# Four graph layers on one core: the second operand of the one-hot comparisons, from a scalar per partition to a broadcast tensor

## The chip, the cores and the metric

The kernel runs on one core of a Trainium2 chip. The metric is the device time of one execution in microseconds (us); the kernel before takes 8948.86 us, the median of 3 runs (8947.07 to 8952.6). One more execution was profiled: it took 8924.39 us, of which the trace spans 8922.5 us.

In the profile PE is TensorE's matmuls and PEld its weight loads, DVE is VectorE, ACT is ScalarE, POOL is GpSimd, and SP is SyncE. A q behind a name (SPq, DVEq) is that engine's sequencer or queue.

## The reference

Four graph layers run one after the other on 6250 nodes of 128 features. The 206250 edges (source, destination) are sorted by destination. Each layer fetches a row of the source node for every edge and sums weighted rows by destination:

```python
edge_index = jnp.stack([src, dst])
x = _layernorm(x + L0(x, src, dst))            # e = [h[src], h[dst]]; a_k = exp(relu(e @ W_att_k)), k = 1..3
                                               # segment sums of a_k and of messages, by dst
x = _layernorm(x + L1(x, edge_index))          # scores = leaky_relu(a_src[src] + a_dst[dst]); softmax over dst
                                               # agg = segment_sum(h[src] * weights, dst)
x = _layernorm(x + L2(x, src, dst, etype, norm))
    # seg = etype * n_nodes + dst
    # agg = segment_sum(h[src] * norm, seg, 32 * n_nodes).reshape(32, n_nodes, 128)
    # node_repr = einsum('rnd,rdf->nf', agg, einsum('rb,bdf->rdf', w_comp, weight)) + h @ loop_weight
x = _layernorm(x + L3(x, edge_index, edge_weight))   # norm = w * dinv[src] * dinv[dst]
                                               # out = segment_sum((x @ W)[src] * norm, dst); batch norm; relu
```

## The kernel before, in words

The sorted edges are cut into 1612 tiles of 128 edges, one edge on each partition. Destinations are cut into blocks of 16 nodes and windows of 32. A pair is a tile and a block that occurs in it; four pairs make a group, and there are 501 groups (502 in the third layer, which wants an even number). Each layer has a gather stage (`attention_edges`, `softmax_edges`, `relation_edges`, `convolution_edges`, called stages 0 to 3 here) and a dense stage behind it that turns the sums into the next layer's input. All engines meet between stages.

**The gathers.** In a gather stage GpSimd does nothing but `gather_rows` (line 907): 1596 indirect DMAs one after another, each of which fetches the 128 source rows of one tile into one of 32 buffers. The numbers of the rows lie in SBUF, in one column of `src_all`. The remaining 16 tiles are fetched row by row from SyncE (`RowByRow`). `pace_gathers`, on SyncE, waits for each group of four gathers to land and then says so by `rows_ready`. It also frees the buffers (`slot_free`) once the groups of pairs that read them are done. GpSimd waits for `slot_free` once in four gathers.

**The work on a group** runs on the other engines, each with its program written out in a fixed order. In stages 0 and 1, for group m, ScalarE copies the score terms that came with the rows (`take_terms`), TensorE multiplies `turned.buf` with the destinations' terms and adds the former (line 1122 or 1599, then line 1125 or 1602, into `zps`), VectorE adds the parts of the scores (line 1160 or 1631), ScalarE takes the exponential, VectorE multiplies the one-hot columns by it (line 1168 or 1659), and TensorE sums the rows by destination (line 1138 or 1616). VectorE adds the result to the accumulator in SBUF (`add_up`, line 981, four adds a group, whose second input lies in PSUM).

**The turned one-hot columns.** `Turned.make` (line 1021) builds them two groups ahead: ScalarE's queue spreads the relative destinations of four pairs over 32 partitions (`RelRows`, [32, 512], bf16), and VectorE compares each with its partition's number `lane` ([P, 1], fp32). The result is bf16. Its order on VectorE in stage 0 is: one-hot by edge (line 1151), scores (1160), turned one-hot (1021), `add_up` of the group before (981), weights (1168). In stage 1 it is: scores (1631), one-hot (1648), weighted one-hot (1652), leaky relu (1640), turned one-hot (1021), `add_up` (981), weights (1659).

**The relations.** In stage 2 `type_one_hot` (line 2038) compares the edge types of four pairs, spread over 128 partitions (`types`, [128, 128], fp32), with `rel_id` ([128, 1], fp32: 0 to 31 four times over). The result, bf16, is TensorE's moving operand for the coefficients (line 1998). On VectorE it stands behind the product of line 2075 ([128, 512], fp32, both inputs in SBUF) and ahead of the adds of line 2052 (second input in PSUM).

Of the kernel before, what the change touches and what calls it, by code (L numbers as in the profile page):

```python
# [28 lines left out]
ALU = mybir.AluOpType  # L29
# [3 lines left out]
P = 128  # L33
# [3 lines left out]
WIN = 32  # L37
# [3 lines left out]
GRP = 4  # L41
# [22 lines left out]
RELS, BASES = 32, 8  # L64
# [8 lines left out]
def bcast_mid(ap, n):  # L73

    return ap.unsqueeze(1).to_broadcast([ap.shape[0], n, ap.shape[1]])


def bcast_last(ap, n):

    return ap.unsqueeze(2).to_broadcast([ap.shape[0], ap.shape[1], n])  # L80
# [20 lines left out]
def at_least(eng, sem, value):  # L101

    if not isinstance(value, int) or value > 0:
        eng.wait_ge(sem, value)
# [7 lines left out]
def on(ins, sem, value):  # L112

    if not isinstance(value, int) or value > 0:
        ins.wait_op(sem, value, "sem-ge")
    return ins
# [636 lines left out]
def window_slice(table, window, width, count=1):  # L753

    cols = table[:, bass.ds(window * width, width * count)]
    return cols if count == 1 else cols.rearrange("p (w c) -> p w c", c=width)


def group(i, m):

    return m if i is None else i * 8 + m


def fours(i, m):

    return m // 4 if i is None else i * 2 + m // 4


def halves(i, m):

    return m // 2 if i is None else i * 4 + m // 2


def plus(eng, n, c):

    return n + c if isinstance(n, int) else eng.to_reg(n + c)


def each_group(eng, first=FIRST):


    def run(step):
        for m in range(first):
            step(None, m)
        with eng.Fori(0, TURNS) as i:
            for m in range(first, first + 8):
                step(i, m)
    return run
# [9 lines left out]
def split_in_three(v, then, exact, parts):  # L798


    for k in range(3):
        then(v.tensor_copy(parts[:, k], exact))
        if k < 2:
            then(v.tensor_tensor(exact, exact, parts[:, k], ALU.subtract))
# [203 lines left out]
class Turned:  # L1008
# [7 lines left out]
    def make(self, v, i, m):  # L1016

        n = group(i, m)
        two_ago = plus(v, n, -1)
        v.wait_ge(self.rel.landed[m % 4], fours(i, m) * 16 + 16)  # L1020
        on(v.tensor_scalar(self.buf[:, m % 2, :], self.rel.rows[:, m % 4, :], self.sh.lane[0:WIN, 0:1], None,
                           op0=ALU.is_equal), self.z_mm, two_ago).then_inc(self.hotT_ok, 1)


def attention_edges(nc, sh, w):
# [871 lines left out]
def relation_edges(nc, sh, w):  # L1897
# [3 lines left out]
    with ExitStack() as ctx:  # L1901
# [6 lines left out]
        types, type_hot = sb("types2", [GRP * RELS, 4, P]), sb("type_hot", [GRP * RELS, 2, P], BF16)  # L1908
        rel_id = sb("rel_id", [GRP * RELS, 1])
# [12 lines left out]
        type_ok, coef_mm, coef_ok, s_ready = sem("type_ok"), sem("coef_mm"), sem("coef_ok"), sem("s_ready")  # L1922
# [107 lines left out]
        @block.vector  # L2030
        def _(v):
            blocks = Table(v, nc, "l2_block", sh.block_all, BLOCKS - 1)

            def type_one_hot(i, m):

                two_ago = plus(v, group(i, m), -1)
                v.wait_ge(types_in[m % 4], fours(i, m) * 16 + 16)
                on(v.tensor_scalar(type_hot[:, m % 2], types[:, m % 4, :], rel_id[:, 0:1], None,
                                   op0=ALU.is_equal), coef_mm, two_ago).then_inc(type_ok, 1)

            def add_blocks(i, m):

                n = group(i, m)
                into = blocks.of(m)
                done, before = plus(v, halves(i, m), 1), plus(v, n, 0)
                last = plus(v, n, 1)
                for u, window in enumerate(into):
                    to = window_slice(sh.acc, window, HALF)
                    if u == 0:
                        at_least(v, added[GRP - 1], before)  # L2050
                    at = HALF * (GRP * (m % 2) + u)
                    ins = v.tensor_tensor(to, to, summed_ps[:, m // 2 % 2, at:at + HALF], ALU.add)
                    if u == 0:
                        on(ins, summed, done)
                    else:
                        on(ins, added[u - 1], last)
                    ins.then_inc(added[u], 1)

            def weigh(i, m):

                n, b = group(i, m), m % 2
                tiles = bass.ds(n * GRP, GRP)
                now, before, two_ago = (plus(v, n, k) for k in (1, 0, -1))
                on(v.tensor_tensor(one_hot[:], bcast_last(sh.rel_half[:, tiles], HALF),
                                   bcast_mid(sh.iota[:, 0:HALF], GRP), ALU.is_equal),
                   s_ready, before).then_inc(hot_ok, 1)
                on(v.tensor_reduce(plain[:], coef_ps[:].rearrange("p (s k) -> p k s", s=3), axis=AX.X, op=ALU.add),  # L2067
                   coef_mm, now).then_inc(plain_ok, 1)
                at_least(v, s_ready, before)
                on(v.tensor_tensor(coef[:], plain[:].rearrange("p (u k) -> p u k", k=BASES),  # L2070
                                   bcast_last(n_all[:, tiles], BASES), ALU.mult),
                   plain_ok, now).then_inc(coef_ok, 1)
                at_least(v, based, two_ago)
                v.wait_ge(hot_ok, now)
                on(v.tensor_tensor(S[:, b], one_hot[:].unsqueeze(2).to_broadcast([P, GRP, BASES, HALF]),
                                   coef[:].unsqueeze(3).to_broadcast([P, GRP, BASES, HALF]), ALU.mult),
                   coef_ok, now).then_inc(s_ready, 1)

            v.memset(comp[:], 0.0).then_inc(comp_zero, 1)
            v.wait_ge(rel_ok, GRP)  # L2080
            v.wait_ge(params, PARAMS)
            split = Chain(v, split_ok)
            split_in_three(v, split.then, comp[:], comp_parts[:])
            v.sem_inc(parts_ok, 1)
            type_one_hot(None, 0)

            @each_group(v, EVEN_FIRST)
            def _(i, m):
                weigh(i, m)
                type_one_hot(i, m + 1)  # L2090
                if not (i is None and m < 4):
                    add_blocks(i, m - 4)
                if m % 4 == 3:
                    blocks.load(i, m - 3)
            for n in range(EVEN_GROUPS - 4, EVEN_GROUPS):
                if n % 4 == 0:
                    blocks.load(None, n)
                add_blocks(None, n)
# [458 lines left out]
```

## Time and profile before

| | before |
|---|---|
| runs | 8948.86 us median (8947.07 to 8952.6) |
| profiled execution | 8924.39 us, span 8922.5 us |
| PE busy | 5047.6 us (57%) |
| PEld busy | 4094.2 us (46%) |
| DVE busy | 4682.0 us (52%) |
| ACT busy | 1897.8 us (21%) |
| POOL busy | 6194.4 us (69%) |
| HBM | 64 GB/s over the span |

A share of busy time says how much of the span an engine executed. GpSimd's gathers leave a fixed gap behind each, which isn't counted as busy, so its 69% is a lower mark of how occupied it is. The page's chain of waits is cut off at the last stage, since the stages' barriers hide what came before; for the gather stages the waits and the windows tell more. All four gather stages are found in the span by the first and last gather of each.

### The profile page before, as it was taken

The numbers are of one execution on the slowest core, as the hardware profiler recorded it, in microseconds if no ns is written. First come the engines' busy times: TensorE is split into PE (matmuls) and PEld (weight loads), VectorE is DVE, ScalarE is ACT, GpSimd is POOL, SyncE is SP. The second block draws the span as 40 slices with busy tenths as digits, with TensorE's granted clock in tenths as the row PEclk, the third lists the DMA queues.
The fourth block names the chain that finished last, engine by engine and source line by source line (L and its number), as shares of the span: only waits on it lengthen the run. The fifth ranks groups of instructions, "written<-read, shape, count | busy, mean of one in ns | idle before, by whom it ended". The sixth has DMA issues, their size and how long they took to land. (4 is left out here: it accounts for less than half of the span.)

```text
span 8922.5 us, 197473 instructions
## 1 busy us (share of the span) xinstructions
PE 5047.6 (57%) x27621; PEld 4094.2 (46%) x27622; DVE 4682.0 (52%) x17833; ACT 1897.8 (21%) x9775; POOL 6194.4 (69%) x6466
## 2 busy tenths in 40 slices
PE   4666666666756666656526666666664444444443
PEld 3555555555644444444426556665653222222222
DVE  5555555555455555555555555555554444444445
ACT  1222222222122222222234444444430000000000
POOL 2777777777177777777637777777755777777772
PEclk6555555555755555555568888788875555555555
DMA  4222222222122222222232222222222222222222
GB/s 123 64 64 64 64 64 64 64 64 60 54 65 65 65 65 65 65 65 65 60 80 68 68 68 68 68 68 68 68 72 64 53 53 53 53 53 53 53 53 75
DMA packets 433625, 577.64 MB, mean 65 GB/s; under 512 B 135535, under 2 KB 322417, under 8 KB 432565
## 3 DMA queue, kind: packets, MB, share of 16 engines
q0 software_dynamic: 206144, 439.44, 20.6%
q10 hardware_dynamic: 135531, 79.84, 3.0%
q1 hardware_dynamic: 91598, 55.33, 2.4%
q14 instruction: 335, 2.74, 0.1%
q8 instruction: 17, 0.28, 0.0%
HBM read 541.06 MB, written 33.08 MB: 64 GB/s over the span
## 5 line engine op out<-in xcount | busy, mean ns | idle before, releaser
L907 POOL DMA_INDIRECT rows<-table_rows,src_all x3192 | 3028.8, 949 | 984.9 <-issue 972.7
L907 POOL DMA_INDIRECT rows<-table,src_all x1596 | 1534.6, 962 | 573.4 <-issue 486.3
L907 POOL DMA_INDIRECT rows<-x,src_all x1596 | 1558.3, 976 | 486.5 <-issue 486.5
L981 DVE TENSOR_TENSOR acc<-acc,out 128x129 f32 (+2 forms) x6012 | 1687.8, 281 | 164.4 <-PE out L2316 0.8
L2316 PE MATMUL out<-rows,S 128*32 x4008 | 920.9, 409 | 1095.4 <-SPq L968 1058.1
L2316 PEld LDWEIGHTS out<-rows,S 128*32 128x32 f32 x4008 | 564.6, 157 | 1451.7 <-issue 1327.7
L2022 PE MATMUL per_base<-S,still 128*128 128x128 f32 x4016 | 669.3, 319 | 740.0 <-issue 489.5
L1616 PE MATMUL out<-rows,S 128*64 x4008 | 981.6, 425 | 164.4 <-DVE S L1659 105.6
L1138 PE MATMUL out<-rows,S 128*128 x4008 | 1011.0, 431 | 111.0 <-DVE S L1168 64.9
L2022 PEld LDWEIGHTS per_base<-S,still 128*128 128x128 f32 x4016 | 586.8, 225 | 808.1 <-issue 664.0
L1138 PEld LDWEIGHTS out<-rows,S 128*128 128x128 f32 x4008 | 870.8, 320 | 154.2 <-issue 152.6
L1616 PEld LDWEIGHTS out<-rows,S 128*64 128x64 f32 x4008 | 784.3, 222 | 207.5 <-issue 206.1
L1970 ACT COPY still<-rows 128x128 f32 x2016 | 507.0, 298 | 1164.6 <-SPq L968 991.3
L2331 DVE TENSOR_TENSOR one_hot<-rel_all,iota 128x128 f32<-128x128 f32 (+1 forms) x502 | 145.7, 290 | 1110.5 <-PE out L2316 1089.5
L2006 PE MATMUL summed_ps<-T,w_base 128*128 128x128 f32 x4016 | 695.8, 345 | 0.8 <-ACT T L1985 0.8
L2006 PEld LDWEIGHTS summed_ps<-T,w_base 128*128 128x128 f32 x4016 | 657.6, 256 | 10.0 <-ACT T L1985 1.0
L2067 DVE TENSOR_REDUCE plain<-coef_ps 128x32 f32<-128x96 f32 x502 | 128.8, 257 | 753.9 <-PE coef_ps L1998 689.7
L1086 ACT COPY terms_of<-rows 128x9 bf16 x2012 | 270.9, 200 | 1097.5 <-SPq L968 988.8
L2417 ACT ACTIVATE own<-y (+1 forms) x7 | 6.7, 951 | 2082.7 <-DVEq L2460 2082.7
L1565 ACT COPY terms_of<-rows 128x3 bf16 x2012 | 264.3, 196 | 844.4 <-SPq L968 738.2
L1160 DVE TENSOR_REDUCE z<-zps 128x12 f32<-128x36 f32 x502 | 97.4, 194 | 648.8 <-PE zps L1125 638.4
L1631 DVE TENSOR_REDUCE z_all<-zps 128x12 f32 (+1 forms) x502 | 85.1, 170 | 650.3 <-PE zps L1602 636.7
(320 smaller groups left out, 5681.1 us busy)
## 6 DMA issues: line engine op xcount, KB each, us to landing
rows<-table_rows,src_all POOLq DMA_INDIRECT x3192
rows<-table SPq DMA_DIRECT2D x2048, 0.5 KB
rows<-table_rows SPq DMA_DIRECT2D x2048, 0.5 KB
rows<-x SPq DMA_DIRECT2D x2048, 0.5 KB
rows<-table_rows SPq DMA_DIRECT2D x2048, 0.5 KB
types<-types_tiled ACTq DMA_DIRECT2D x506, 64.0 KB
l_rel_rows<-rel_tiled ACTq DMA_DIRECT2D x1010, 32.0 KB
rows<-table,src_all POOLq DMA_INDIRECT x1596
```

What stands on the lines that cost most here:

```text
L907: pool.indirect_dma_start(out=rows[:, t % RING, :], out_offset=None, in_=table[:, :], in_offset=bass.IndirectOffsetOnAxis(ap=sh.src_all[:, ...
L981: ins = v.tensor_tensor(to, to, out[0:rows, m % 2, u, 0:width], ALU.add)
L1086: ins = act.copy(terms_of[:, b, u, :], flat_bf[:, bass.ds(slot * (2 * TROW) + 2 * (D + 1), 9)])
L1138: mm = pe.matmul(out[:, b, u, 0:AROW], S[:, b, u].rearrange("p k d -> p (k d)"), flat[:, bass.ds(slot * TROW, AROW)], start=True, stop=True)
L1565: ins = act.copy(terms_of[:, b, u, :], flat_bf[:, bass.ds(slot * (2 * TROW) + 2 * (D + 1), 3)])
L1616: mm = pe.matmul(out[0:2 * WIN, b, u, 0:AROW], S[:, b, u].rearrange("p k d -> p (k d)"), flat[:, bass.ds(slot * TROW, AROW)], start=True, ...
L1970: ins = act.copy(still[:, b, u, :], flat[:, bass.ds(slot * D, D)])
L2006: mm = pe.matmul(summed_ps[:, b, 0:2 * GRP * HALF], w_base[:, k, :], T[:, b, k].rearrange("p g u d -> p (g u d)"), start=k == 0, stop=k == ...
L2022: mm = pe.matmul(per_base[:, b, u, :], still[:, b, u, :], S[:, b, u].rearrange("p k d -> p (k d)"), start=True, stop=True)
L2067: on(v.tensor_reduce(plain[:], coef_ps[:].rearrange("p (s k) -> p k s", s=3), axis=AX.X, op=ALU.add), coef_mm, now).then_inc(plain_ok, 1)
L2316: mm = pe.matmul(out[0:WIN, b, u, 0:D], S[:, b, u, :], flat[:, bass.ds(slot * D, D)], start=True, stop=True)
L2331: on(v.tensor_tensor(one_hot[:, b], bcast_last(sh.rel_all[:, tiles], WIN), bcast_mid(sh.iota[:], GRP), ALU.is_equal), summed, two_ago).the ...
```

## The change

Both comparisons keep their inputs, their output, their place and their wait. The form changes: before, the instruction is a `tensor_scalar` with one tensor and a scalar per partition; now it is a `tensor_tensor` whose second tensor is the same [P, 1] column, read again and again with a step of 0. Line 1021 is executed 1006 times in stages 0 and 1, line 2038 503 times in stage 2. No instruction moves or is added on any engine: the listing of each engine's program before and after differs in these two forms alone (and in line numbers, which grow by one from line 1022 and by two from line 2040 on).

```diff
@@ -1018,8 +1018,9 @@
         n = group(i, m)
         two_ago = plus(v, n, -1)
         v.wait_ge(self.rel.landed[m % 4], fours(i, m) * 16 + 16)
-        on(v.tensor_scalar(self.buf[:, m % 2, :], self.rel.rows[:, m % 4, :], self.sh.lane[0:WIN, 0:1], None,
-                           op0=ALU.is_equal), self.z_mm, two_ago).then_inc(self.hotT_ok, 1)
+        on(v.tensor_tensor(self.buf[:, m % 2, :], self.rel.rows[:, m % 4, :],
+                           self.sh.lane[0:WIN, 0:1].to_broadcast([WIN, GRP * P]), ALU.is_equal),
+           self.z_mm, two_ago).then_inc(self.hotT_ok, 1)
@@ -2035,8 +2036,9 @@
                 two_ago = plus(v, group(i, m), -1)
                 v.wait_ge(types_in[m % 4], fours(i, m) * 16 + 16)
-                on(v.tensor_scalar(type_hot[:, m % 2], types[:, m % 4, :], rel_id[:, 0:1], None,
-                                   op0=ALU.is_equal), coef_mm, two_ago).then_inc(type_ok, 1)
+                on(v.tensor_tensor(type_hot[:, m % 2], types[:, m % 4, :],
+                                   rel_id[:, 0:1].to_broadcast([GRP * RELS, P]), ALU.is_equal),
+                   coef_mm, two_ago).then_inc(type_ok, 1)
```

## Rows read from the trace of the kernel before

**Rows 1.** Windows from first to last gather of stages 0 to 3.

```profile
core 0: us, PE busy (x) PEld busy (x) DVE busy (x) ACT busy (x) POOL busy (x), PEclk, DMA share, GB/s
193.60:2214.50 2020.90, 1226.35 (x6470) 1026.03 (x6470) 1176.87 (x3977) 486.74 (x2989) 1534.55 (x1596) 0.53 0.28 64
2441.00:4442.00 2001.00, 1199.38 (x6470) 946.77 (x6470) 1161.33 (x4975) 411.03 (x2491) 1514.66 (x1596) 0.51 0.28 65
4590.00:6635.00 2045.00, 1307.09 (x8451) 1230.33 (x8451) 1063.08 (x4478) 844.64 (x3980) 1558.27 (x1596) 0.81 0.26 68
6768.00:8768.40 2000.40, 915.42 (x3984) 560.92 (x3984) 831.60 (x2990) 0.00 (x0) 1514.09 (x1596) 0.54 0.20 54
```

**Rows 2.** GpSimd's gathers by tensor: duration ns min/median/max, then its waits.

```profile
L907 POOL DMA_INDIRECT rows<-table_rows,src_all x3192: 940/944/1188, 2441.0 to 8767.4; - x200
L907 POOL DMA_INDIRECT rows<-table,src_all x1596: 938/944/1326, 193.6 to 2213.6; - x200
L907 POOL DMA_INDIRECT rows<-x,src_all x1596: 940/944/1467, 4590.1 to 6633.7; - x200
...
POOL rows L907 <- issue: 1945.5, 6382, 0.3
```

**Rows 3.** VectorE's groups by form: count, busy us, mean ns, idle before.

```profile
L981 DVE TENSOR_TENSOR acc<-acc,out 128x129 f32 x2004 | 577.8, 288 | 52.9 <-issue 0.3
L981 DVE TENSOR_TENSOR acc<-acc,out 32x128 f32 x2004 | 552.5, 276 | 59.5 <-PE out L2316 0.8 <-DVE acc L981 0.4
L1021 DVE TENSOR_SCALAR l_hotT<-l_rel_rows,lane 32x512 bf16<-32x512 bf16 x1006 | 366.4, 364 | 5.3 <-DMA l_slot_wide<-slot_wide 4.9
L2075 DVE TENSOR_TENSOR S<-one_hot,coef 128x512 f32<-128x512 f32 x502 | 347.7, 693 | 17.2
L2334 DVE TENSOR_TENSOR S<-one_hot,w_all 128x128 f32<-128x128 f32 x502 | 146.7, 292 | 17.3 <-DVE one_hot L2331 0.2
L2038 DVE TENSOR_SCALAR type_hot<-types,rel_id 128x128 bf16<-128x128 f32 x503 | 143.3, 285 | 0.1
```

**Rows 4.** Timeline of stage 2: start us, length us; L2075 begins ahead of a gather.

```profile
4640.74 0.69 DVE L2075 TENSOR_TENSOR S<-one_hot,coef 128x512 f32<-128x512 f32 x1
4640.80 1.45 POOL L907 DMA_INDIRECT rows<-x,src_all  x1 [0.30 <-issue]
...
4646.26 0.76 DVE L2075 TENSOR_TENSOR S<-one_hot,coef 128x512 f32<-128x512 f32 x1
4646.30 0.94 POOL L907 DMA_INDIRECT rows<-x,src_all  x1 [0.30 <-issue]
...
5502.39 0.69 DVE L2075 TENSOR_TENSOR S<-one_hot,coef 128x512 f32<-128x512 f32 x1
5502.88 1.01 POOL L907 DMA_INDIRECT rows<-x,src_all  x1 [0.30 <-issue]
5503.00 0.28 DVE L2038 TENSOR_SCALAR type_hot<-types,rel_id 128x128 bf16<-128x128 f32 x1
```

**Rows 5.** Timeline of stage 0: L1021 and L981 against the gathers.

```profile
554.87 0.39 DVE L1021 TENSOR_SCALAR l_hotT<-l_rel_rows,lane 32x512 bf16<-32x512 bf16 x1
554.94 0.95 POOL L907 DMA_INDIRECT rows<-table,src_all  x1 [0.30 <-issue]
...
1004.87 1.24 DVE L981 TENSOR_TENSOR acc<-acc,out 128x129 f32 x4
1005.14 0.94 POOL L907 DMA_INDIRECT rows<-table,src_all  x1 [0.30 <-issue]
...
1008.92 0.34 DVE L1021 TENSOR_SCALAR l_hotT<-l_rel_rows,lane 32x512 bf16<-32x512 bf16 x1
1008.94 0.94 POOL L907 DMA_INDIRECT rows<-table,src_all  x1 [0.30 <-issue]
...
1024.02 0.34 DVE L1021 TENSOR_SCALAR l_hotT<-l_rel_rows,lane 32x512 bf16<-32x512 bf16 x1
1024.14 1.04 POOL L907 DMA_INDIRECT rows<-table,src_all  x1 [0.31 <-issue]
```

**Rows 6.** Timeline of stage 1: L1021 between two gathers.

```profile
3508.65 0.94 POOL L907 DMA_INDIRECT rows<-table_rows,src_all  x1 [0.30 <-issue]
3509.00 0.33 DVE L1021 TENSOR_SCALAR l_hotT<-l_rel_rows,lane 32x512 bf16<-32x512 bf16 x1
3509.90 0.94 POOL L907 DMA_INDIRECT rows<-table_rows,src_all  x1 [0.31 <-issue]
```

**Rows 7.** Waits on VectorE: us in total, times, longest.

```profile
DVE z L1160 <- PE zps L1125: 638.4, 322, 3.6
DVE z_all L1631 <- PE zps L1602: 636.7, 340, 6.2
```

**Rows 8.** Timeline of VectorE behind stage 0's last gather, which began at 2213.6.

```profile
2226.90 0.33 DVE L1021 TENSOR_SCALAR l_hotT<-l_rel_rows,lane 32x512 bf16<-32x512 bf16 x1
2227.16 1.26 DVE L981 TENSOR_TENSOR acc<-acc,out 128x129 f32 x4
2229.45 0.56 DVE L1168 TENSOR_TENSOR S<-S,a 128x384 f32<-128x384 f32 x1 [1.03 <-issue]
```

## The prediction, made before the changed kernel was run

> **What bounds the kernel now.** I first read the windows of the four gather stages [rows 1]. Together they take 8067 us of the 8922.5 us span. In each, GpSimd is busy for 1514 to 1558 us. To see what fills the rest I went to its waits [rows 2]: 1945.5 us of idle time ahead of the gathers, 6382 times, never over 0.3 us, and all of it "issue". So a gather costs 0.944 us (the median) and a gap of 1945.5 / 6382 = 0.305 us, together 1.249 us; 1596 of them make 1993 us, against 2001 us measured in stage 1. GpSimd never waits for a free buffer. The gather stages last exactly as long as GpSimd needs to issue its gathers, and nothing that the other engines do can shorten or lengthen them, unless it changes the length of a gather or lags so far that buffers run out.
>
> VectorE isn't the bound: it is busy for 1177 of 2021 us in stage 0 and 1161 of 2001 us in stage 1. Some gathers are longer than 0.944 us, though, up to 1.33 us in stage 0 and 1.47 us in stage 2 [rows 2]. The sum by stage is the view that matters: 1514.1 us in stage 3, 1514.7 in stage 1, 1534.6 in stage 0, 1558.3 in stage 2 [rows 1], for the same 1596 gathers. Something adds 20.5 us to stage 0 and 44.2 us to stage 2.
>
> **What lengthens a gather.** The timeline shows it. In stage 2, L2075 begins 0.06 us ahead of a gather, ends 0.63 us into it, and the gather takes 1.45 us, 0.51 longer than the median. Another, at 5502.39, ends 0.20 us into a gather that takes 1.01, 0.07 longer [rows 4]. In both cases the extra time is the end of the VectorE instruction, counted from the gather's start, less about 0.13 us. When the same instruction begins only 0.04 us ahead, the gather takes 0.94 and L2075 itself takes 0.76 instead of 0.69 [rows 4]. I read this as a resource that both want at the start of a gather, where it reads its row numbers: whoever has it first keeps it to its end. L981, whose second input lies in PSUM, runs across the gather's start at 1005.14 and costs it nothing [rows 5]. The comparison of before can do the same: begun 0.12 us ahead and 0.34 us long it costs 1.04 - 0.94 = 0.10 us (0.34 - 0.12 - 0.13 = 0.09), while 0.07 or 0.02 us ahead it costs nothing [rows 5]; so it takes the resource some 0.1 us behind its start, and a `tensor_tensor` some 0.05 us behind.
>
> **The change, part by part.**
>
> *Length of line 1021.* A `tensor_tensor` of 128 elements takes 292 ns and one of 512 takes 693 ns [rows 3], which is 1.04 ns an element and about 158 ns at the outset. Fewer partitions change little (288 ns for 128 partitions, 276 ns for 32, L981 in rows 3). The new comparison has 512 elements, two inputs in SBUF, and an fp32 second operand, so I take L2075's 693 ns against 364 ns now: +0.33 us, 1006 times, +331 us of VectorE, half in each stage. The bounds are 364 ns, if bf16 data let it run as fast as today, and 693 ns.
>
> *Beside what it lies.* VectorE goes from 1177 to 1343 of 2021 us in stage 0 and from 1161 to 1327 of 2001 us in stage 1, and it waits 322 and 340 times for TensorE there, 638 and 637 us in all [rows 7]. 166 us a stage fit in. As VectorE time they cost nothing inside the stages. Were that cover gone, they would cost 331 us.
>
> *Collisions.* This is the term that counts. A gather is now delayed if a comparison begins between 0.05 and 0.56 us ahead of its start (0.69 - 0.13 = 0.56), by 0.56 less that lead, so by 0.51 us at most. How often does that happen? If the starts lay evenly over the 1.249 us of a gather's turn, the mean would be (0.56² - 0.05²) / 2 / 1.249 = 0.125 us a comparison, 1006 x 0.125 = 126 us. The nearest row is L2075, as long and as exposed: stage 2 has 44.2 us more gather time than stage 3, and L2075 runs 502 times, so 0.088 us each, and 1006 x 0.088 = 89 us. The starts don't lie evenly: for two groups of three, they follow the landing of the rows, which follows the gathers. In stage 0 the comparison often begins right at a gather's start (0.02, 0.07 and 0.12 us ahead in rows 5), where 0.03 us decide between 0 and 0.51 us; were all 322 awaited ones of [rows 7] caught at 0.51, that would be 164 us. In stage 1 line 1640 and two one-hot products stand between, and the comparison begins early in a turn, 0.90 us ahead of the next gather [rows 6], out of reach of 0.56. None at all would be 0. Between 126 and 89 I take the middle, 108 us, most of it in stage 0.
>
> *What goes.* The comparisons of before cost something themselves: evenly spread, with 0.34 us and a reach from 0.10 to 0.21 us, (0.21² - 0.10²) / 2 / 1.249 = 0.014 us each, 14 us in all. But stage 1 as a whole stands only 0.6 us over stage 3, and stage 0's 20.5 us are to be shared with its product of line 1168. I take 5 us off.
>
> *Line 2038.* 285 ns become 292 [rows 3]; +3.5 us of VectorE, hidden under its waits in stage 2 (1063 of 2045 us busy). It may begin 0.05 instead of 0.10 us ahead of a gather and still catch it: (0.16² - 0.05²) / 2 / 1.249 = 0.009 us against 0.005, x 503 = +2 us.
>
> *The ends.* Behind the last gather the last groups are worked off with VectorE nearly back to back [rows 8]. Three comparisons in each of two stages at +0.33 us, of which the waits behind them may hide half: +1 us.
>
> The sum is 108 - 5 + 2 + 1 = +106 us. On the profiled execution's own 8924.39 us that gives 9030 us with a span of some 9028 us. The median of the runs shown is 24 us above that execution, and the same step on it gives 9055 us.
>
> The Trainium skill bears on this in SBUF — State Buffer, section SBUF: two separate sides: VectorE and GpSimd share one pair of ports, an exclusive lock that is kept for the whole instruction, and it is wanted by VectorE instructions in a two-port mode and, only against a GpSimd instruction that reads SBUF, by those with two SBUF inputs. The delays of [rows 4], 0.51 and 0.07 us behind an instruction with two SBUF inputs, agree, and so do the 0 us of L981. By the lock's first half the old comparison would be the worse neighbour, and its removal a gain: that is the third rival below.
>
> **Rivals.**
>
> *No lock, no change.* The second operand is one element per partition, 32 partitions wide. If the engine reads it once and leaves the shared resource alone, only -5 to +3 us remain, about 8949 us. For it: none of the rows has a constant as the whole second input. Against: L2075 and L2334 also read inputs with a step of 0, and L2075 collides [rows 4].
>
> *Buffers run out.* If the 0.33 us came on the path of each group, by a lag of VectorE that reaches the buffers, the time would be up to +331 us, 9280 us. Against: 678 us of VectorE's time would remain idle in stage 0 (2021 - 1343) and the waits of [rows 7] are spread over two thirds of the groups.
>
> *Faster.* If it is the old, faster form that holds the gathers up by whatever of stage 0's 20.5 and stage 2's 44.2 us lies behind it, and the new one doesn't, the gathers fall to stage 3's 1514.1 us everywhere: 0.6 + 20.5 + 44.2 = -65 us, 8884 us. It decides as soon as the old comparison costs over 0.1 us each (106 us over 1006). For it: 1.04 us at 1024.14 [rows 5]. Against: in [rows 4] the delayed gather of 5502.88 began before the old comparison behind L2075 did, at 5503.00, stage 1 with 503 old comparisons has 0.6 us of delay in all, and 364 ns reach less far than 693.
>
> *Locked in step.* A delayed gather moves the following landings; if the pattern settles where each comparison falls on a gather's start, stage 0 alone would pay 164 us and stage 1 its even share of 63 us: +227 us, 9176 us.
>
> **How the numbers follow.** Two runs of this kernel are told apart from about 0.2%, 18 us. I give the forecast (+40 to +170 us) 74%, in step or in a lag of buffers (over +170) 8%, no lock 11%, faster 5%, and 2% to a small loss between 18 and 40 us. Slower is then 74 + 8 + 2 = 84%, and I add 1 from the upper edge of no lock: 85%; the same 10%; faster 5%. The range holds the time 8 times in 10: from +36 us, 8985 us, to +176 us, 9125 us.
>
> **What would show it.** Right: in the profile after, line 1021 at about 690 ns, DVE busy up by some 330 us; gather busy time at 1514 us in stage 3 as before, some 60 to 80 us more in stage 0, 20 to 45 us more in stage 1, within 5 us of 1558 in stage 2; more gathers over 1.3 us in stages 0 and 1, with a maximum near 1.45 us; the gap ahead of gathers still 0.305 us. Wrong: line 1021 near 350 ns (the form is as fast), or 690 ns with gathers at 0.944 us (no lock), or idle time of GpSimd over 0.3 us (buffers), or stage 2 falling towards 1514 us (the old form was the cause).

## The result, and the profile after

The changed kernel takes 9145.51 us (median of 6, 9133.64 to 9147.0) against 8949.12 us: 196 us slower, ratio 1.0215, 95% interval 1.0204 to 1.0226. The forecast was 9055 us with a range of 8985 to 9125 us. The direction is as forecast; the size, 196 us instead of 106, is 1.85 times the forecast and lies outside the range. Of the executions behind all times in this document, two (16641.49 us in experiment 1, 9416.36 us in experiment 13) fell in a slower state and are left out.

The gather stages take all of it. These are their windows after, from first to last gather of stages 0 to 3 (columns as in [rows 1]):

```profile
core 0: us, PE busy (x) PEld busy (x) DVE busy (x) ACT busy (x) POOL busy (x), PEclk, DMA share, GB/s
190.80:2385.00 2194.20, 1248.46 (x6470) 1037.40 (x6470) 1287.56 (x3977) 486.80 (x2989) 1707.55 (x1596) 0.52 0.24 59
2612.00:4662.00 2050.00, 1211.07 (x6468) 958.40 (x6469) 1306.48 (x4974) 411.07 (x2491) 1563.18 (x1597) 0.50 0.25 63
4811.00:6858.00 2047.00, 1306.52 (x8451) 1231.69 (x8451) 1066.73 (x4474) 845.93 (x3980) 1560.13 (x1600) 0.81 0.24 68
6993.00:8991.50 1998.50, 913.77 (x3984) 558.96 (x3984) 831.77 (x2991) 0.00 (x0) 1511.18 (x1596) 0.54 0.19 54
```

Against [rows 1], stage 0 is 173 us longer, stage 1 49 us, stage 2 2 us longer and stage 3 2 us shorter, 222 us in all. That is also the difference of the two spans (9145.1 and 8922.5 us). It exceeds the medians' 196 us because the profiled execution of before lies 24.7 us below the median of its runs (8924.39 against 8949.12) and that of after 1.5 us above.

GpSimd's tile view after, and its waits, answer to [rows 2]:

```profile
L907 POOL DMA_INDIRECT rows<-table_rows,src_all x3192: 943/947/1437, 2612.4 to 8990.5; - x200
L907 POOL DMA_INDIRECT rows<-table,src_all x1596: 943/947/1469, 190.8 to 2384.5; - x200
L907 POOL DMA_INDIRECT rows<-x,src_all x1596: 942/947/1463, 4811.8 to 6857.9; - x200
...
POOL rows L907 <- issue: 1946.6, 6382, 0.3
```

The gaps are unchanged (1946.6 us against 1945.5, none over 0.3): GpSimd still waits for no buffer. The median gather is 3 ns longer, which is 19 us over 6384 of them. That isn't the change's doing: in two later traces of the same changed kernel (experiments 5 and 12) the median is 944 ns, as before. Since no trace of the kernel before has 947 ns, it stays open whether its runs of 8949 us, 25 us slower than its profiled execution, had them too. The rest is in the long gathers, whose maximum is now 1.47 us in stage 0 and 1.44 us in stages 1 and 3 together.

VectorE's groups after, by form (compare [rows 3]), and its waits ahead of the scores (compare [rows 7]):

```profile
L1021 DVE TENSOR_TENSOR l_hotT<-l_rel_rows,lane 32x512 bf16<-32x512 bf16 x1006 | 679.2, 675 | 5.2 <-DMA l_slot_wide<-slot_wide 4.9
L2077 DVE TENSOR_TENSOR S<-one_hot,coef 128x512 f32<-128x512 f32 x502 | 348.0, 693 | 17.2
L1169 DVE TENSOR_TENSOR S<-S,a 128x384 f32<-128x384 f32 x502 | 278.6, 555 | 128.6 <-issue 128.0 <-ACT a L1072 0.5
...
DVE z L1161 <- PE zps L1126: 722.5, 334, 3.5
DVE z_all L1632 <- PE zps L1603: 540.7, 315, 6.0
```

The comparison is 675 ns long, 311 ns more than before, and VectorE waits no less in stage 0 than it did (722 us against 638). In stage 1 it waits 96 us less (541 against 637), but is busy there for only 1306 of 2050 us. Its load is covered; what grew is the length of the gathers.

This is a pattern that repeats through stage 0 of the changed kernel (timeline: start us, length us):

```profile
1247.92 0.68 DVE L1021 TENSOR_TENSOR l_hotT<-l_rel_rows,lane 32x512 bf16<-32x512 bf16 x1
...
1248.17 1.25 POOL L907 DMA_INDIRECT rows<-table,src_all  x1 [0.30 <-issue]
1248.53 1.24 DVE L981 TENSOR_TENSOR acc<-acc,out 128x129 f32 x4
1249.68 0.55 DVE L1169 TENSOR_TENSOR S<-S,a 128x384 f32<-128x384 f32 x1
1249.73 1.33 POOL L907 DMA_INDIRECT rows<-table,src_all  x1 [0.30 <-issue]
```

The comparison ends 0.43 us into the gather of 1248.17, which takes 1.25 us, 0.31 over a free one. That is the forecast's collision. But the comparison's end has now fixed when the gather ends: 0.82 us later, and the next one starts 1.13 us after the comparison's end. VectorE meanwhile does its four adds and starts the product of line 1169 1.08 us after that same end, 0.05 us ahead of the gather. So the product catches the second gather too, and costs 0.38 us more (1.33 us).

Here is the sum over all gathers of both traces: each that is over 10 ns longer than its trace's median is put down to the VectorE instruction with two inputs in SBUF that was under way at its start. In us:

| instruction (line before) | before | after |
|---|---|---|
| stage 0: comparison (1021) | 5.0 | 88.6 |
| stage 0: product (1168) | 22.5 | 106.4 |
| stage 1: comparison (1021) | 0.7 | 16.4 |
| stage 1: product (1659) | 2.3 | 27.5 |
| stage 1: one-hot and its product (1648, 1652) | 5.2 | 9.0 |
| stage 2: product (2075) | 50.6 | 45.5 |
| stage 2: comparison (2038) | 0.9 | 4.3 |
| stage 3: one-hot (2331) | 7.7 | 1.1 |

The comparison of line 1021 gained 99 us and the products behind it 109 us. A comparison or product is called caught here when it delays a gather. Of 275 caught comparisons in stage 0, 192 are followed by a caught product at the very next gather, as above, 149 of these products beginning 41 to 60 ns ahead of it; behind 69 more the product is caught at the gather after that one. Products behind a caught comparison make 90 us of delay, those behind a free one 18 us (some 2 us of this stand at the one-hot, line 1151, in the table).

### The profile page after: what moved, and what is told of

Read it like the earlier page. It is cut to its first block and busy times, and to the rows that moved or that the text cites. A ratio compares the mean times of both kernels' runs of the same rounds, so it can differ in the third digit from the quotient of the medians.

```text
span 9145.1 us, 197473 instructions
## 1 busy us (share of the span) xinstructions
PE 5077.0 (56%) x27621; PEld 4116.4 (45%) x27622; DVE 4946.3 (54%) x17833; ACT 1899.1 (21%) x9775; POOL 6412.5 (70%) x6466
## 5 line engine op out<-in xcount | busy, mean ns | idle before, releaser
L907 POOL DMA_INDIRECT rows<-table_rows,src_all x3192 | 3074.6, 963 | 985.5 <-issue 973.3
L907 POOL DMA_INDIRECT rows<-table,src_all x1596 | 1708.0, 1070 | 574.6 <-issue 486.6
L981 DVE TENSOR_TENSOR acc<-acc,out 128x129 f32 (+2 forms) x6012 | 1681.7, 280 | 162.6 <-PE out L2318 0.8
L1021 DVE TENSOR_TENSOR l_hotT<-l_rel_rows,lane 32x512 bf16<-32x512 bf16 x1006 | 679.2, 675 | 5.2 <-DMA l_slot_wide<-slot_wide 4.9
L1126 PE MATMUL zps<-terms_of,ident_bf 128*128 128x36 bf16 x502 | 105.8, 211 | 642.3 <-ACT terms_of L1087 640.7
```

The costliest lines, as they stand in the source:

```text
L907: pool.indirect_dma_start(out=rows[:, t % RING, :], out_offset=None, in_=table[:, :], in_offset=bass.IndirectOffsetOnAxis(ap=sh.src_all[:, ...
L981: ins = v.tensor_tensor(to, to, out[0:rows, m % 2, u, 0:width], ALU.add)
L1021: on(v.tensor_tensor(self.buf[:, m % 2, :], self.rel.rows[:, m % 4, :], self.sh.lane[0:WIN, 0:1].to_broadcast([WIN, GRP * P]), ALU.is_equa ...
```

## The experiments

Each run is compared with the kernel before on the same chip and occasion; there that kernel took 8924.6 to 8927.2 us. Gather rows of a profile are in us busy and mean ns; the row with `table_rows` holds stages 1 and 3 together, 3028.8 us before.

**1. The comparison of relations alone.** Line 2038 in the new form, line 1021 in the old.

> Only line 2038 (stage 2) takes the new form. Theory (a VectorE instruction with two SBUF inputs that is under way when a gather starts holds the gather up to its end): the comparison is 292 instead of 285 ns and catches gathers a little earlier, so stage 2's gather time stays within 5 us of the 1558 us of before and the whole within 5 us of the kernel before. Rival (the old form with its fast mode was what delayed stage 2's gathers): stage 2 falls towards 1514 us, 44 us faster. Rival (any form of two SBUF inputs adds its own even share): up to +15 us.

8931.25 us against 8924.64, ratio 1.0003 (0.9993 to 1.0013): no difference clear of noise.

```profile
L907 POOL DMA_INDIRECT rows<-x,src_all x1596 | 1561.9, 979 | 486.4 <-issue 486.4
```

Stage 2 is at 1561.9 us instead of 1558.3: nothing is gained by the old form's absence, and the forecast's 2 us are about right. The rival in which the old, faster form held the gathers up is out for stage 2; for stage 0 experiment 8 takes it out, where the gathers shorten to 1511.3 us with the old comparisons kept.

**2 and 3. Line 1021, one stage at a time.**

```diff
+        if self.name == "l0":      # experiment 3: "l1"
+            on(v.tensor_tensor(...))        # the new form
+        else:
+            on(v.tensor_scalar(...))        # the old one
```

> Only line 1021 in stage 0 takes the new form. Theory: the loss belongs to the phase in which VectorE's long instructions stand to the gathers, stage by stage; stage 0's gather time rises from 1535 to about 1708 us and the others stay, +173 us on the whole. Rival (delays carry over from one stage to the next, or come from the state of the chip in that run, as the 3 ns on every gather of the changed kernel): the sum over the two stages run apart is not that of the change.

> Only line 1021 in stage 1 takes the new form. Theory: stage 1's gather time rises from 1515 to about 1563 us, the others stay, +48 us; together with the run of stage 0 alone this makes the change's whole difference within 15 us. Rival: as for stage 0 alone.

Stage 0 alone: 9028.95 us, +104, ratio 1.0111 (1.0094 to 1.0128), gathers at 1641.1 us. Stage 1 alone: 8970.58 us, +46, ratio 1.0047 (1.0031 to 1.0064), `table_rows` at 3077.4 us. Stage 1 is as in the changed kernel (+49 us). Stage 0 isn't: +104 us where the changed kernel had +173, which I had expected here too.

**5 and 12. The changed kernel again,** on two later occasions.

> The changed kernel once more, beside the three below. The two stages run apart gave +104 and +46 us, 150 together, where the change measured +196 us, and in its trace each gather was 3 ns longer (947 ns median against 944) and stage 0's product of line 1169 began 42 ns ahead of a gather in 200 cases, at the very edge. Theory: the loss depends on a few ns of phase, so it differs from run to run or chip to chip between +140 and +200 us. Rival (the two stages' losses don't add up, whatever the chip): +196 us again, with 944 ns gathers.

> The changed kernel beside the three above, as their base. Theory: +140 to +200 us on the kernel before, nearer +159 where a gather's median is 944 ns and nearer +196 where it is 947 ns. Rival: +159 us whatever the median.

9085.82 us against 8927.2, ratio 1.0179 (1.0162 to 1.0196), and 9082.8 against 8926.64, ratio 1.0181 (1.0164 to 1.0198): +159 and +156 us. The parts add up to that: 104 us (stage 0), 46 us (stage 1) and 3 to 7 us (stage 2, within the noise) make 153 to 157. So the change costs 156 to 159 us here and 196 us in the first measurement. The excess is in stage 0:

```profile
L907 POOL DMA_INDIRECT rows<-table,src_all x1596 | 1641.0, 1028 | 570.1 <-issue 486.4 <-POOLq L165 83.8
```

1641.0 us in experiment 5, 1707.6 us in the first trace. By the same summing as above, 182 comparisons are caught instead of 275 (58 us instead of 89) and the product costs 73 us instead of 106. In the first trace VectorE starts the awaited scores (line 1161) 2.59 us after the end of the last gather that they need, in experiments 5 and 12 2.65 us (medians over the groups that waited less than 3.2 us). Within 0.1 us of a gather's start, on either side, lie 111 of the 499 comparisons in the first trace, 172 in experiment 5. This fits a phase (where VectorE's starts fall between two gathers) that decides, but the 0.06 us were not varied by themselves, and a comparison's place is also shifted by the catches before it. The median length of a gather doesn't sort the cases: experiment 7 has 947 ns as the first trace has, and 178 caught comparisons.

**4. The comparison's column in PSUM.** Everything else as changed.

```diff
+        self.lane_ps = ps(f"{name}_lane", [WIN, 1])      # filled once a stage
-                           self.sh.lane[0:WIN, 0:1].to_broadcast([WIN, GRP * P]), ALU.is_equal),
+                           self.lane_ps[:, 0:1].to_broadcast([WIN, GRP * P]), ALU.is_equal),
```

> The changed kernel, with the column of line 1021 in PSUM (copied there once a stage): the comparison still is a tensor_tensor of about 0.69 us and still shifts all that VectorE does behind it, but it has only one input in SBUF. Theory of the shared input: it delays no gather itself, so of the 196 us its own part goes; what stays is what the later start of the products of lines 1168 and 1659 costs. If its own catches are about half, stage 0's gather time is 1600 to 1640 us and the whole +60 to +110 us. Rival A (only the comparison itself delays gathers, the products are as before): within 10 us of the kernel before. Rival B (length alone counts, not where the inputs lie): no change against the changed kernel, +196 us.

8940.35 us against 8924.64, ratio 1.0016 (1.0007 to 1.0026): +16 us instead of +159.

```profile
L1028 DVE TENSOR_TENSOR l_hotT<-l_rel_rows,l_lane 32x512 bf16<-32x512 bf16 x1006 | 673.2, 669 | 0.3
...
L907 POOL DMA_INDIRECT rows<-table_rows,src_all x3192 | 3042.3, 953 | 984.9 <-issue 972.7 <-ACTq L2287 12.2
...
L907 POOL DMA_INDIRECT rows<-table,src_all x1596 | 1529.5, 958 | 573.4 <-issue 486.3 <-POOLq L165 87.1
```

This is the run that decides. The comparison is as long (669 ns), what follows it is put off as far behind it, and stage 0's gathers take 1529.5 us, 5 less than before the change. So neither length nor load nor a later product costs anything in stage 0; only the second input in SBUF does. I had expected +60 to +110 us, taking the product's 106 us for an effect of its later start. They aren't: without caught comparisons the product's delays are 19 us, as before the change. Stage 1 keeps 13 us, nearly all at its product (15.7 us against 2.3): there the later start does cost.

**6. The products' factors in PSUM.** The comparisons stay as changed.

```diff
-        z, zr, a = (sb(name, [P, 2, GRP, 3]) for name in ("z0", "zr0", "a0"))
+        z, zr = (sb(name, [P, 2, GRP, 3]) for name in ("z0", "zr0"))
+        a = ps("a0", [P, 2, GRP, 3])
-        a = sb("a1", [P, 2, GRP])
+        a = ps("a1", [P, 2, GRP])
```

> The changed kernel, with the factors a of the products of lines 1169 (stage 0) and 1660 (stage 1) in PSUM, so that these products have one input in SBUF. The comparisons stay as changed. Theory of the knock-on (a caught comparison lets the gather go at a fixed time, and the next gather then starts just behind the product, which catches it too): the products' 106 us in stage 0 and 28 us in stage 1 go, the comparisons' own 60 to 90 us in stage 0 and 16 us in stage 1 stay, +60 to +110 us on the kernel before. Rival (each instruction that is freed is replaced by the next of the group with two SBUF inputs): the whole stays within 30 us of the changed kernel.

8973.94 us against 8927.2, ratio 1.0058 (1.0041 to 1.0074): +47 us, less than the +60 to +110 expected.

```profile
L907 POOL DMA_INDIRECT rows<-table_rows,src_all x3192 | 3045.1, 954 | 985.0 <-issue 972.8 <-ACTq L2279 12.2
L907 POOL DMA_INDIRECT rows<-table,src_all x1596 | 1557.5, 976 | 574.4 <-issue 486.4 <-POOLq L165 88.0
```

The products cost nothing now, and the comparisons 48.5 us in stage 0 and 21.8 us in stage 1. That is the size of the comparison's own catches, 70 us in all, when nothing follows them. The two cures aren't additive: freeing the comparison takes 143 us off the changed kernel (+16 in place of +159, on two chips), freeing the products 112 us, though the whole is 159.

**7. A pause ahead of the product.** A memset of 32 elements per partition, in stage 0.

```diff
+                v.memset(idle[:, m % 2, :], 0.0)        # [P, 32]
                 weigh(i, m + 1)
```

> The changed kernel, with an additional memset of 32 elements (some 0.1 us, no input) on VectorE ahead of stage 0's product of line 1169 (all lines below shift by one). Nothing is taken away. Theory of the knock-on: the product now begins behind the start of the gather that it caught by 42 ns, and its catches of 384 ns go; the changed kernel gets faster by 50 to 90 us though VectorE has more to do. Rival (VectorE's load is what costs): slower by 0 to 50 us.

9044.57 us against 8927.2, ratio 1.0131 (1.0114 to 1.0148): +117 us, 41 us faster than experiment 5 on the same chip, with 43 us more for VectorE to do. That is the direction expected, but less than the 50 to 90 us.

```profile
2255.82 0.68 DVE L1021 TENSOR_TENSOR l_hotT<-l_rel_rows,lane 32x512 bf16<-32x512 bf16 x1
...
2255.89 1.43 POOL L907 DMA_INDIRECT rows<-table,src_all  x1 [0.30 <-issue]
2256.43 1.24 DVE L981 TENSOR_TENSOR acc<-acc,out 128x129 f32 x4
2257.62 0.09 DVE L1192 MEMSET idle<- 128x32 f32 x1
2257.62 0.60 DVE L1170 TENSOR_TENSOR S<-S,a 128x384 f32<-128x384 f32 x1
2257.63 0.94 POOL L907 DMA_INDIRECT rows<-table,src_all  x1 [0.30 <-issue]
```

The comparison catches its gather as before (1.43 us). The product, however, now begins 0.01 us ahead of the next one instead of 0.05, and that gather is free (0.94 us); it is the product that is held, for 0.60 instead of 0.55 us. The product's total in stage 0 falls from 73 to 38 us. The knock-on hangs on 0.04 us.

**9, 13 and 14. Other pauses.** All in stage 0: the same memset ahead of the comparison (9), one of 192 elements there (13), and one of 192 elements ahead of the product (14).

> The changed kernel, with a memset of 32 elements (0.1 us, no input) on VectorE ahead of stage 0's comparison of line 1021 instead of ahead of the product. Theory: the awaited comparisons, which begin up to 0.15 us ahead of a gather, then begin behind its start and don't catch it, and their products don't either; 30 to 60 us faster than the changed kernel on the same chip, though VectorE has more to do. Rival (VectorE's load is what costs): slower by 0 to 50 us.

> The changed kernel with a memset of 192 elements (about 0.25 us, which moves what follows by about 0.2 us) on VectorE ahead of stage 0's comparison. Theory of phase: the awaited comparisons, which begin up to 0.15 us ahead of a gather, begin behind its start instead; by the leads of the third run of the changed kernel, shifted by 0.2 us, the comparison's own delays in stage 0 fall from 57 to about 40 us, and their knock-on on the product with them, 20 to 45 us faster than the changed kernel's +156 to +159 us, +115 to +140 us. Rival (VectorE's load costs): 0.2 us for each of 501 groups on top, up to +100 us slower than the changed kernel.

> The changed kernel with the memset of 192 elements ahead of stage 0's product of line 1169, which moves it by about 0.2 us. Theory of the knock-on: behind a caught comparison the product began 0.04 or 0.18 us ahead of the next gather; it now begins behind its start or just at it and catches nothing there, so the product's part in stage 0 falls from 73 us to 10 to 30 us (what it catches without a caught comparison), against 38 us with the short memset; the whole is +90 to +120 us. Rival (the catches only move to other groups): within 15 us of the changed kernel.

| | time | ratio to before | stage 0: comparison, product |
|---|---|---|---|
| 12, changed | 9082.8 | 1.0181 (1.0164 to 1.0198) | 57, 72 us |
| 9, short, ahead of comparison | 9078.09 | 1.0169 (1.0152 to 1.0187) | 54, 77 us |
| 13, long, ahead of comparison | 9129.74 | 1.023 (1.021 to 1.0251) | 53, 96 us, and 29 us |
| 14, long, ahead of product | 9071.1 | 1.0159 (1.0142 to 1.0176) | 67, 37 us, and 14 us |

Here all three expectations failed. The short memset (9) moved the comparison by 0.04 us and did nothing. The long one ahead of the comparison (13) made the kernel some 48 us slower, where I had worked out 20 to 45 us faster from the leads of experiment 12 shifted by 0.2 us. The third numbers of the table are delays of gathers that began while the memset was under way. In 13 they belong to the comparison behind it:

```profile
305.06 0.22 DVE L1187 MEMSET idle<- 128x192 f32 x1
305.07 1.56 POOL L907 DMA_INDIRECT rows<-table,src_all  x1 [0.30 <-issue]
305.19 0.61 DVE L1021 TENSOR_TENSOR l_hotT<-l_rel_rows,lane 32x512 bf16<-32x512 bf16 x1
```

The comparison is recorded from 0.12 us behind the gather's start, and still the gather is 0.62 us longer, which is the comparison's end (0.73 us into the gather) less 0.11 us. So behind a memset the comparison catches gathers that it should have missed by its lead, and its part in 13 is some 82 us, not fewer than the 57 us of experiment 12. Why the records differ from the leads there isn't shown. The pause behind the comparison (14) did lower the product's part, from 72 to 37 us, or to 51 us with its share of the last column, but not to the 10 to 30 us expected, and the comparison's part rose from 57 to 67 us. The whole, +145 us instead of +90 to +120, is within 15 us of the changed kernel: that was the rival, the catches only move. Shifting a table of leads isn't enough: every moved instruction changes what is caught later. The total under another phase can't be read from the present one.

**8, 10 and 11. Taking the second SBUF input away.** In 8 the kernel before, with `a` of both stages and `coef` of stage 2 in PSUM; in 10 the changed kernel, with these and the comparison's column in PSUM; in 11 the kernel before, with nearly all second inputs of the gather stages in PSUM.

```diff
-        coef, plain = sb("coef", [P, GRP, BASES]), sb("plain", [P, GRP * BASES])
+        coef, plain = ps("coef", [P, GRP, BASES]), sb("plain", [P, GRP * BASES])    # 8, 10
+        coef, plain = ps("coef", [P, GRP, BASES]), ps("plain", [P, GRP * BASES])    # 11
-        one_hots = sb("one_hot1", [P, 2, GRP, WIN])
+        one_hots = ps("one_hot1", [P, 2, GRP, WIN])                  # 11, so in stage 3 too
+        iota_ps, iota_ok = ps("iota1", [P, WIN]), sem("iota_in1")    # 11, so in all four stages
```

> The kernel before (old comparisons), with the small factors of the three long products in PSUM: a of line 1168, a of line 1659 and coef of line 2075. Theory: stage 2's gather time falls from 1558 to about 1514 us, stage 0's from 1535 to about 1515 us, 60 to 70 us faster than the kernel before. Rival (the old comparisons, or the phase, keep the gathers as long): within 15 us of the kernel before.

> The changed kernel, with the comparison's column of line 1021 and the factors of all three long products in PSUM. VectorE's instructions are as long and in the same order as in the changed kernel. Theory: nothing long with two SBUF inputs is left in stages 0 to 2, so the gathers take about 1512 us a stage and the time is that of the kernel before with its products in PSUM, 75 to 85 us faster than the kernel before, though the comparisons are still 0.67 us long. Rival (the length of the comparison costs something of its own): slower than that by over 10 us.

> The kernel before with a second input in PSUM for nearly every VectorE instruction of the gather stages that had two in SBUF: the counting row of the one-hot comparisons in all stages, the one-hot columns of stages 1 and 3, a of stage 0, plain and coef of stage 2 (the one-element comparisons of lines 1021 and 2038 keep their scalar form). Theory: the delays that are left beside 1507 us a stage (some 23 us over four stages in the run with the three long products alone) mostly go; 85 to 100 us faster than the kernel before. Rival: the copies into PSUM and its slower reading cost as much; within 5 us of the run with the three products alone, 78 us faster.

8849.48 us (8), ratio 0.9912 (0.9896 to 0.9929); 8849.1 us (10), ratio 0.9917 (0.99 to 0.9934); 8836.65 us (11), ratio 0.9905 (0.9889 to 0.9922), the fastest version: 90 us faster than the kernel before and 246 us faster than the changed one. Against the kernel before on the same chip, 8 is 78 us faster (60 to 70 expected), 10 is 78 us faster (75 to 85 expected) and 11 is 90 us faster (85 to 100 expected). The gathers of the three, in this order:

```profile
L907 POOL DMA_INDIRECT rows<-table_rows,src_all x3192 | 3024.6, 948 | 984.9 <-issue 972.7 <-ACTq L2277 12.2
L907 POOL DMA_INDIRECT rows<-table,src_all x1596 | 1511.3, 947 | 570.1 <-issue 486.3 <-POOLq L165 83.8
L907 POOL DMA_INDIRECT rows<-x,src_all x1596 | 1508.2, 945 | 486.4 <-issue 486.4
```

```profile
L907 POOL DMA_INDIRECT rows<-table_rows,src_all x3192 | 3024.4, 947 | 984.9 <-issue 972.7 <-ACTq L2288 12.2
L907 POOL DMA_INDIRECT rows<-x,src_all x1596 | 1510.9, 947 | 486.4 <-issue 486.4
L907 POOL DMA_INDIRECT rows<-table,src_all x1596 | 1508.7, 945 | 573.6 <-issue 486.3 <-POOLq L165 87.3
```

```profile
L907 POOL DMA_INDIRECT rows<-table_rows,src_all x3192 | 3013.5, 944 | 985.0 <-issue 972.8 <-ACTq L2286 12.2
L907 POOL DMA_INDIRECT rows<-table,src_all x1596 | 1509.3, 946 | 574.4 <-issue 486.3 <-POOLq L165 88.1
L907 POOL DMA_INDIRECT rows<-x,src_all x1596 | 1507.3, 944 | 486.4 <-issue 486.4
```

Experiments 8 and 10 differ in 0.3 us of comparison, 1006 times, and take the same time. In experiment 11, with nearly every collision gone, the gather is 944 to 946 ns in the mean, as in the median. Stage 2's 44 us over stage 3, which the forecast took as its yardstick, were indeed delays by line 2075: they go with its second input. The yardstick was a little short, since stage 3 has 7.7 us of delays of its own and line 2075 makes 50.6 us in the sum above.

## Why the prediction was wrong

- *What bounds the kernel.* Right. The gather stages hold 222.4 of the 222.6 us between the two spans, and GpSimd never waits for a buffer in either.
- *What lengthens a gather.* Right: by the end of the VectorE instruction, counted from the gather's start, less about 0.12 us (0.43 - 0.31 at 1248.17), if it began some 0.05 us ahead. Experiment 4 shows that it is the second SBUF input that counts. The Trainium skill states in SBUF — State Buffer, section SBUF: two separate sides, that two SBUF inputs suffice for a VectorE instruction to contend with a GpSimd instruction that reads SBUF. Experiment 4 agrees: 143 us went with one operand of one element per partition. "Whoever has it first keeps it to its end" holds for VectorE alone, though. Where the gather comes first, line 2075 is 0.07 us longer (0.76 us at 4646.26 in [rows 4]) and line 1169 0.05 us longer (2257.62 in experiment 7), neither by the gather's 0.94 us.
- *Length of line 1021.* 675 ns against 693 forecast; right within 3%.
- *Beside what it lies.* Right: 313 us more of VectorE (679.2 - 366.4) cost nothing by themselves (experiments 4 and 10).
- *Collisions.* Here it failed. The term was 108 us for the comparison's own catches: 105 us in the first trace, 78 in experiment 5, 70 where nothing follows (experiment 6). That the first of these meets 108 is in part luck, since the same kernel gave 78 later. What the step left out is that a catch fixes when the next gather starts, in relation to what VectorE does next. In stage 0 that puts the next gather 0.05 us behind the start of the product, and the product's delays went from 22.5 to 106 us; in stage 1 from 2.3 to 27.5 us (in experiment 5 to 73 and 34 us). The step counted the added instruction's delays and kept all others as they were.
- *Where.* The forecast had 60 to 80 us for stage 0 and 20 to 45 for stage 1; measured 173 and 49, and in experiment 5 106 and 51. I had sized the term by an even spread and by stage 2's mean, and weighed neither against the chain of starts behind a caught comparison.
- *What goes, line 2038, the ends.* The comparisons of line 1021 before cost 6 us by the sum over their catches (5 forecast), line 2038 3 us more (2 forecast), and 0.2 us lie outside the stages (1 forecast).
- *The rivals.* "Locked in step" named the feedback but priced it wrongly, as every awaited comparison at 0.51 us (+227 us), and got 8% together with the buffers. The knock-on on another instruction wasn't among the rivals. No lock is excluded by experiment 4, buffers by the gaps, and faster by experiments 1 and 8.
- *The range.* It had to reach 196 us and ended at 176. The later +156 and +159 us would have lain inside, by luck: the products' added delays, 82 us in experiment 5 (73 + 34 - 25), were missing from the sum there too, and the comparison's own catches were 30 us fewer than forecast. The 37 to 40 us between the first measurement of the change and the later ones were not foreseen either; how they come about stays open but for the 0.06 us of phase seen in the traces.

## What to carry to other kernels

Where GpSimd issues indirect DMAs back to back and sets the time, look at where the inputs of VectorE's instructions lie before their length: an operand in PSUM, even a broadcast column, takes the instruction out of the gathers' way, and three small tensors moved there made this kernel 78 us faster. When an instruction is made able to hold up another engine, don't only count its own catches; follow one catch through the next turn and see what the shifted engine then meets. A cost that hangs on leads of 0.04 us can be bounded, but not read off a table of present phases.

## What the runs showed of the hardware

- A `tensor_tensor` over 32 partitions, whose second input is a single element per partition in SBUF, holds up an indirect DMA on GpSimd as much as a full one: 1.43 us instead of 0.94 at 2255.89 (experiment 7), where line 2075's over 128 partitions made one of 1.45 us [rows 4].
- The margin is sharp. A product begun 0.05 us ahead of a gather delays it by 0.38 us; begun 0.01 us ahead it delays it by nothing and is itself 0.05 us longer (timelines after and of experiment 7). Behind a memset it is another: there a comparison recorded 0.12 us behind the gather's start delayed it by 0.62 us (experiment 13).
- With the second input in PSUM the same comparison takes 669 ns against 675 to 678, and the products of lines 1169 and 2077 549 and 687 ns against 555 and 693: in these forms the move costs VectorE nothing.
- More work for VectorE made the kernel faster: 501 memsets of 85 ns, 41 us less (experiment 7 against 5).
